# Expert layer: bias products in runs of four, three PSUM bank pairs for the mixed weights, two banks for the applied products

**Profile.** The page is one execution under the profiler, slowest core; times in us unless marked ns, Lnnn a source line. Parts: engine busy times, 40 slices in busy tenths (PEclk is TensorE's granted clock), DMA queues, the critical chain, the costliest instruction groups (busy, mean ns, idle before and its releaser), DMA issues. The chain is left out here.

```text
span 2523.4 us, 60898 instructions
## 1 busy us (share of the span) xinstructions
PE 2407.6 (95%) x24196; PEld 1494.0 (59%) x24196; DVE 1727.2 (68%) x3179; ACT 1190.3 (47%) x2482; POOL 1794.4 (71%) x1395
## 2 busy tenths in 40 slices
PE   5999999999999999999999999999989788889998
PEld 3666666666666666666666666666654222355555
DVE  5766666666666666666666666666656899867775
ACT  3344443444444444444444444434336688645654
POOL 5878787878788787878787787878740499755441
PEclk9999999999999999999999999999999899989999
DMA  7899999989899999999898998999963300057663
GB/s 205 174 192 182 193 186 182 187 185 195 177 195 181 188 186 189 186 177 200 177 197 181 187 187 185 189 180 194 200 121 88 72 1 1 1 116 133 127 122 80
DMA packets 1153020, 397.44 MB, mean 158 GB/s; under 512 B 1071264, under 2 KB 1123120, under 8 KB 1152608
## 3 DMA queue, kind: packets, MB, share of 16 engines
q1 hardware_dynamic: 1152736, 393.55, 78.9%
HBM read 124.97 MB, written 4.19 MB: 51 GB/s over the span
## 5 line engine op out<-in xcount | busy, mean ns | idle before, releaser
L606 PE MATMUL psum<-yN,hT 128*128 128x384 f16 x3072 | 776.0, 327 | 14.2 <-DMA lT<-xT 8.9
L607 PE MATMUL psum<-yN,lT 128*128 128x192 f16 x3072 | 754.2, 246 | 0.0
L590 PE MATMUL psum<-yT,Q 128*128 128x512 f16 (+2 forms) x4096 | 744.7, 334 | 0.0
L590 PEld LDWEIGHTS psum<-yT,Q 128*128 128x128 f16 x4096 | 377.2, 97 | 374.3 <-issue 87.7
L896 DVE TENSOR_REDUCE mx<-psum 128x1 f32<-128x801 f32 (+1 forms) x512 | 501.2, 987 | 83.8 <-PE psum L590 74.7
L546 POOL TENSOR_TENSOR pl<-prob,ph 128x1601 f16<-128x1601 f32 x128 | 414.1, 3235 | 169.6 <-DVE ph L905 132.4
L546 POOL TENSOR_TENSOR xT<-xT 128x1601 f16<-128x1601 f32 x128 | 413.2, 3228 | 167.9 <-DVE xT L905 106.5
L769 ACT ACTIVATE prob<-psum,nb 128x1601 f32<-128x1601 f32 x128 | 204.4, 1597 | 497.7 <-DVE nb L898 497.7
L769 ACT ACTIVATE xT<-psum,nb 128x1601 f32<-128x1601 f32 x128 | 204.4, 1597 | 496.2 <-DVE nb L898 490.6
L606 PEld LDWEIGHTS psum<-yN,hT 128*128 128x128 f16 x3072 | 300.9, 98 | 207.5 <-issue 17.4
L905 DVE CAST xT<-xT 128x1601 f16<-128x1601 f32 x128 | 155.1, 1211 | 222.8 <-ACT xT L769 222.8
(11 more groups left out here) (211 smaller groups left out, 3359.2 us busy)
## 6 DMA issues: line engine op xcount, KB each, us to landing
stage<-in_ctxN SPq DMA_DIRECT2D x96, 384.0 KB
wnat<-in_WF SPq DMA_DIRECT2D x31, 512.0 KB, 4.7
stage<-in_ctxT SPq DMA_DIRECT2D x32, 400.5 KB
stage<-in_ctxT SPq DMA_DIRECT2D x64, 200.2 KB
stage<-in_ctxT SPq DMA_DIRECT2D x32, 400.0 KB
stage<-in_ctxT SPq DMA_DIRECT2D x64, 200.0 KB
OT<-Oh SPq DMA_TRANSPOSE x256, 3.0
stage<-in_ctxR SPq DMA_DIRECT2D x64, 48.8 KB
```

The lines of the kernel that those rows point to most:

```text
L590: ins = pe.matmul(psS[:, lo:hi], Q[p % 2][:, q, b, tt * P:(tt + 1) * P], yT[b][:, y, lo:hi], start=False, stop=(n == 3))
L606: pe.matmul(psO[:, 0:2 * CTX], hT[G % 2][:, n, :], yN[b][:, n, :], start=(n == 0), stop=False)
L607: pe.matmul(psO[:, 0:CTX], lT[G % 2][:, n, :], yN[b][:, n, 0:CTX], start=False, stop=False)
```

**Starting point.**

| what | value |
|---|---|
| time, median of 3 (lowest to highest) | 2523.7 us (2522.49 to 2523.91) |
| the profiled execution, its own time | 2525.2 us |
| its span | 2523.4 us |
| PE busy in the span | 2407.6 us (95%) |
| DVE / ACT / POOL busy | 68% / 47% / 71% |
| 2260 to 2300 us, PE / DVE / ACT / POOL busy | 39.84 / 26.70 / 23.47 / 19.75 us |
| 2380 to 2420 us, the same | 38.00 / 30.26 / 24.04 / 20.46 us |
| DMA share in these two stretches | 0.87 / 0.63 |
| L1866, bias products, 96x128 f16, x128 | 29.4 us busy, mean 230 ns |
| L1871, first layer applied, 128x128 f32, x2048 | 83.7 us busy |
| L1900, second layer applied, 128x256 f32, x1024 | 68.7 us busy |
| L1973 / L1941, copies of mixed weights, x128 each | 156.5 / 131.0 us busy |

**Task.**

```python
def _L0_ffn_ref(hidden_states, gW1, gb1, gW2, gb2, eW1, eb1, eW2, eb2):
    x = jnp.transpose(hidden_states, (1, 0, 2))          # 64 x 32 x 256 here
    h = jax.nn.relu(jnp.einsum('bsh,oh->bso', x, gW1) + gb1)
    gate = jnp.einsum('bsh,eh->bse', h, gW2) + gb2
    g = gate.mean(axis=1)
    W1 = jnp.einsum('be,eoi->boi', g, eW1)               # mixed weights, 64 x 1024 x 256
    b1 = g @ eb1
    W2 = jnp.einsum('be,eoi->boi', g, eW2)
    b2 = g @ eb2
    y = jax.nn.relu(jnp.einsum('bsi,boi->bso', x, W1) + b1[:, None, :])
    y = jnp.einsum('bsi,boi->bso', y, W2) + b2[:, None, :]
    return jnp.transpose(y, (1, 0, 2))
```

**Modification.** The bias products of a bank (four `q`) are issued together ahead of the first of its applied products, and only the first of the four starts the bank anew. Mixing goes through three pairs of banks (0 to 5) in turn; ScalarE always copies the first pair of a step, VectorE the second, and in the even halves from the second on, in every second step, ScalarE also copies the lower half (one bank) of VectorE's pair. The applied products have banks 6 and 7 alone, so a bank is used again after two uses instead of four. The transposes stand one step later, ahead of the step's applied products. The diff in full:

```diff
@@ -1737,8 +1737,8 @@
         g_step = sem("g_step")
         g_rows = sem("g_rows")
         mixed = [sem(f"mixed{i}") for i in range(2)]
-        kept_even = sem("kept_even")
-        kept_odd = sem("kept_odd")
+        kept_near = sem("kept_near")
+        kept_far, kept_part = sem("kept_far"), sem("kept_part")
 
         def load_natural(sp, st):
             ob, q = divmod(st, 4)
@@ -1774,20 +1774,40 @@
         QUADS = [range(2 * k, 2 * k + 2) for k in range(8)]
         block = ctx.enter_context(nc.Block())
 
-        def mix_psum(n):
-            return psum[:, 1024 * (n % 2):1024 * (n % 2) + 1024]
+        def slot(n, pair):
+
+            return (2 * n + pair) % 3
 
         def apply_bank(n):
-            return bank(psum, 4 + n % 4)
-
-        def mixed_out(st, u):
-            s, cols = st % 4, slice(16 * u, 16 * u + 16)
+            return bank(psum, 6 + n % 2)
+
+        UPPER, LOWER, BOTH = slice(0, 4), slice(4, 8), slice(0, 8)
+
+        def mixed_out(n, pair, part):
+            st, v = divmod(n, 4)
+            s, lo = st % 4, 16 * (2 * v + pair) + 2 * part.start
+            cols = slice(lo, lo + 2 * (part.stop - part.start))
             if s < 2:
                 return W1[s][:, :, cols].rearrange("p t (g a) -> p t g a", a=2)
-            return W2[:, :, (s - 2) * P + 16 * u:(s - 2) * P + 16 * u + 16].rearrange("p t (g a) -> p t g a", a=2)
-
-        def mixed_in(n):
-            return mix_psum(n).rearrange("p (g t a) -> p t g a", g=8, a=2)
+            return W2[:, :, (s - 2) * P + cols.start:(s - 2) * P + cols.stop].rearrange("p t (g a) -> p t g a", a=2)
+
+        def mixed_in(n, pair, part):
+            lo = 1024 * slot(n, pair) + P * part.start
+            return psum[:, lo:lo + P * (part.stop - part.start)].rearrange("p (g t a) -> p t g a", t=T, a=2)
+
+        def shared(n):
+
+            return n >= 8 and n // 8 % 2 == 0 and n % 2 == 1
+
+        def parts(n):
+
+            return sum(shared(m) for m in range(n))
+
+        def wait_far(pe, n):
+
+            pe.wait_ge(kept_far, n)
+            if parts(n):
+                pe.wait_ge(kept_part, parts(n))
 
         @block.sync
         def _(sp):
@@ -1834,42 +1854,45 @@
                     h, g = divmod(i, 2)
                     for q in (2 * pair, 2 * pair + 1):
                         r = slice(32 * q, 32 * q + 32)
-                        ins = pe.matmul(bank(psum, q)[:, P * h:P * h + P], tiles[st % 3][h][r, v, :],
+                        ins = pe.matmul(bank(psum, 2 * slot(n, pair) + q % 2)[:, P * h:P * h + P], tiles[st % 3][h][r, v, :],
                                         Gbd[g][r, :, :].rearrange("p t a -> p (t a)"), start=(g == 0), stop=(g == 1))
                     if i == 7:
                         ins.then_inc(mixed[pair], 1)
 
-
-                early = 2 * (n % 2)
+                if n >= 2:
+                    wait_far(pe, n - 1)
+                step(0, 0)
                 if n:
-                    pe.wait_ge(kept_even, n)
-                for i in range(early):
-                    step(i, 0)
-                if n:
-                    pe.wait_ge(kept_odd, n)
+                    pe.wait_ge(kept_near, n)
                 for i in range(8):
-                    if i + early < 8:
-                        step(i + early, 0)
+                    if i + 1 < 8:
+                        step(i + 1, 0)
                     step(i, 1)
+
+            def bias1(ob, G):
+                if ob == G == 0:
+                    pe.wait_ge(g_rows, 3)
+                    pe.wait_ge(eb_done, 5)
+                if G >= 2:
+                    pe.wait_ge(h_kept, 4 * ob + G - 1)
+                elif ob:
+                    pe.wait_ge(added, 8 * (ob - 1) + 6 + G + 1)
+                for r in range(4):
+                    q = 4 * G + r
+                    pe.matmul(apply_bank(G)[:, r * P:(r + 1) * P], Gexp[0:96, 4 * q:4 * q + 4, :].rearrange("p t b -> p (t b)"),
+                              eb1s[0:96, ob * P:(ob + 1) * P], start=(r == 0), stop=False)
 
             def apply1(ob, q):
                 G, r = divmod(q, 4)
-                if ob == q == 0:
-                    pe.wait_ge(g_rows, 3)
-                    pe.wait_ge(eb_done, 5)
                 if q == 0:
-                    pe.wait_ge(kept_even, 16 * ob + 8)
-                    pe.wait_ge(kept_odd, 16 * ob + 8)
-                if r == 0 and ob:
-                    pe.wait_ge(added, 8 * (ob - 1) + 4 + G + 1)
+                    pe.wait_ge(kept_near, 16 * ob + 8)
+                    wait_far(pe, 16 * ob + 8)
                 ps = apply_bank(G)[:, r * P:(r + 1) * P]
-                pe.matmul(ps, Gexp[0:96, 4 * q:4 * q + 4, :].rearrange("p t b -> p (t b)"), eb1s[0:96, ob * P:(ob + 1) * P],
-                          start=True, stop=False)
                 for k in range(2):
                     for j in range(4):
                         t = 4 * q + j
                         ins = pe.matmul(ps[32 * j:32 * j + 32, :], xT[:, k, t * B:(t + 1) * B], W1[k][:, t, :],
-                                        start=False, stop=(k == 1))
+                                        start=False, stop=(r == 3 and k == 1))
                 if r == 3:
                     ins.then_inc(h_done, 1)
 
@@ -1882,16 +1905,16 @@
             def apply2(ob, q):
                 Q, r = divmod(q, 2)
                 if q == 0:
-                    pe.wait_ge(kept_even, 16 * ob + 16)
-                    pe.wait_ge(kept_odd, 16 * ob + 16)
+                    pe.wait_ge(kept_near, 16 * ob + 16)
+                    wait_far(pe, 16 * ob + 16)
                 if q % 4 == 0:
                     pe.wait_ge(h_kept, 4 * ob + q // 4 + 1)
                 if r == 0:
-                    if Q < 4:
-                        pe.wait_ge(h_kept, 4 * ob + Q + 1)
+                    if Q < 2:
+                        pe.wait_ge(h_kept, 4 * ob + 2 + Q + 1)
                     else:
-                        pe.wait_ge(added, 8 * ob + Q - 4 + 1)
-                ps = apply_bank(4 + Q)[:, r * C:(r + 1) * C]
+                        pe.wait_ge(added, 8 * ob + Q - 2 + 1)
+                ps = apply_bank(Q)[:, r * C:(r + 1) * C]
                 if ob == 0:
                     pe.matmul(ps, Gexp[0:96, 4 * q:4 * q + 4, :].rearrange("p t b -> p (t b)"), eb2s[0:96, :],
                               start=True, stop=False)
@@ -1922,10 +1945,12 @@
                         keep_clock(3 if k % 2 == 0 else 5)
 
                     if second:
+                        if k in (3, 5, 7):
+                            turn(ob, k // 2 - 1)
+                        if k in (0, 1, 4, 6):
+                            bias1(ob, (k + 1) // 2)
                         for q in QUADS[k]:
                             apply1(ob, q)
-                        if k in (2, 4, 6):
-                            turn(ob, k // 2 - 1)
                     elif ob:
                         if k == 0:
                             turn(ob - 1, 3)
@@ -1936,10 +1961,12 @@
         def _(act):
             def keep_mixed(st, v):
 
-                pair = v % 2
-                act.wait_ge(mixed[pair], 4 * st + v + 1)
-                act.activation(mixed_out(st, 2 * v + pair), mixed_in(pair), ACT.Copy)\
-                   .then_inc(kept_odd if pair else kept_even, 1)
+                n = 4 * st + v
+                act.wait_ge(mixed[0], n + 1)
+                act.activation(mixed_out(n, 0, BOTH), mixed_in(n, 0, BOTH), ACT.Copy).then_inc(kept_near, 1)
+                if shared(n):
+                    act.wait_ge(mixed[1], n + 1)
+                    act.activation(mixed_out(n, 1, LOWER), mixed_in(n, 1, LOWER), ACT.Copy).then_inc(kept_part, 1)
 
             def keep_pre(ob, G):
                 act.wait_ge(h_done, 4 * ob + G + 1)
@@ -1968,16 +1995,17 @@
         @block.vector
         def _(dve):
             def keep_mixed(st, v):
-                pair = 1 - v % 2
-                dve.wait_ge(mixed[pair], 4 * st + v + 1)
-                dve.tensor_copy(mixed_out(st, 2 * v + pair), mixed_in(pair)).then_inc(kept_odd if pair else kept_even, 1)
+                n = 4 * st + v
+                part = UPPER if shared(n) else BOTH
+                dve.wait_ge(mixed[1], n + 1)
+                dve.tensor_copy(mixed_out(n, 1, part), mixed_in(n, 1, part)).then_inc(kept_far, 1)
 
             def add(ob, Q):
                 dve.wait_ge(u_done, 8 * ob + Q + 1)
                 if ob:
                     dve.wait_ge(added, 8 * (ob - 1) + Q + 1)
                 x = X[:, 2 * Q:2 * Q + 2, :].rearrange("p q c -> p (q c)")
-                dve.tensor_tensor(x, apply_bank(4 + Q), x, ALU.add).then_inc(added, 1)
+                dve.tensor_tensor(x, apply_bank(Q), x, ALU.add).then_inc(added, 1)
 
             def bias_rows(n):
                 if n == 0:
```

**Outcome.** The edit saved 0.58% of the run time.

The changed kernel takes 2509.5 us (median of 4, 2508.24 to 2512.99) against 2523.8 us before: 14.3 us less, ratio 0.9942 with a 95% interval of 0.9929 to 0.9955. The profiled execution took 2512.99 us itself. The part ahead of the expert layer, which the change does not touch, was 4.8 us longer in it (the first mixing product starts at 2228.3 us, before at 2223.5 us). This part varies: in the six traces of this study the first mixing product starts between 2220.8 and 2229.2 us. The layer alone, from there to the end of the span, went from 299.9 to 282.9 us, 17.0 us less.

A forecast was written before the change was run, and what follows sets the result against it. In the expert layer PE was taken to bound odd halves and VectorE even ones. Savings of 10.5, 6.5 and 10 us, less about 1 us for two applied banks, gave 26 us less: 2498 us, range 2489 to 2511.

The forecast's parts named there:

- Fewer changes of tile form in the halves that apply the first layer: Expert layer, PE-bound halves: bias products in runs of four save 10.5 us, applied groups side by side 6.5 us.
- bias products in runs: PE-bound halves: three of four changes of tile form go, 96 times 0.11 us, 10.5 us.
- applied products side by side: PE-bound halves: two groups of applied products stand together, 0.1 us for each of 64 steps, 6.5 us.
- The halves that apply the second layer bound by VectorE: Even halves: VectorE's 1.91 us a step falls, PE then about 1.7 us; six halves of eight steps gain 10 us.
- Two applied banks cost about 1 us: Last half, additions barely in time: two applied banks instead of four cost perhaps 1 us.
- The feared case: Bias runs and second-layer pairs wait for ScalarE or VectorE: 0.68 us in 50 steps, 34 us, 2532 us; slower given 0.04.
- the sum itself: Whole kernel: the terms for the expert layer add up to 26 us less, 2498 us.

**Why the prediction came true only in part.**

The forecast was 2498 us (2489 to 2511) for 26 us less; the time is 2509.5 us, 14.3 us less, inside the range, near its slow end. The range held, but nothing in the forecast spoke of what used it up. **The main cause of the measured outcome:** the change removes 26 to 28 us of TensorE's work and waits in the expert layer, and TensorE, now faster, waits about 11 us more for its own instructions, whose loading is late beside the traffic of the expert weights. With that traffic left out, the kernels before and after took 2519.4 and 2493.9 us, 25.5 us apart.

- **Fewer changes of tile form in the halves that apply the first layer: right.** I forecast 10.5 us for the bias products in runs and 6.5 us for applied products side by side, 17 us. Without disturbance such a half went from 18.06 us to 15.84 or 15.96 us (read in the changed kernel without weight traffic), 2.1 to 2.2 us in each of eight, 17 to 18 us. Four bias products take 0.33 us instead of 0.64 us. Two groups of applied products side by side saved 0.15 us a step, where I had counted 0.1 us, from rows of the second layer.
- **The halves that apply the second layer bound by VectorE: right.** I forecast 1.9 to 1.7 us a step and 10 us in six halves. The step is 1.68 to 1.74 us; a half fell from 15.92 to 14.09 us, 11.0 us in six.
- **Two applied banks cost about 1 us: right.** In the last half, which only applies, TensorE's row of 128 products grew from 7.11 to 7.84 us. The feared case, in which bias runs and second-layer pairs wait for ScalarE or VectorE throughout (2532 us), did not occur: without weight traffic the waits for ScalarE sum to 1.8 us in 230 us, and those for VectorE do not appear.
- **The step that failed: the sum itself.** It took for granted that TensorE would run at the speed that engines and banks allow, and had no term for the supply of instructions. Over 237 us of the layer, gaps at the borders of blocks of 256 instructions grew by 12.2 us with the traffic (3.2 to 15.4 us) and by 0.9 us without it. The traces agree: without the traffic the change made the layer 27.6 us shorter, with it 17.0 us, 10.6 us apart. (The whole kernel gained 14.3 us in the medians; the part ahead of the layer, which varies by several us between executions, is in that number.) The sign was to be seen before: the trace had waits on "issue" of up to 0.73 us in the middle of runs of like products, at just these places, in a layer where DMA was 70% busy.
- **How the loss arises.** A block must arrive while the one ahead of it runs. In the changed kernel the instruction packet starts a median 1.51 us after the border, moves for 1.1 us, and where TensorE had to wait it went on 1.3 to 1.65 us after the packet's end: about 4.0 us together (an estimate from these medians), in the worst block 6.1 us. The block ahead would last 3.96 us at the median if nothing held it up. In the kernel before the same sum is about 3.7 us against 4.63 us, and in the changed kernel without the traffic about 3.2 us against 3.96 us. So the faster kernel has no slack left for a packet that starts late.
- **Not only the pace.** The two parts of the change, each alone, made the layer about equally short (291.4 and 290.5 us in the traces). With the bias products in runs alone, the DMA share of 2260 to 2490 us stayed at 0.71 (before 0.70) and the packets' median start at 1.25 us (before 1.26). With the new banks and ScalarE's share alone they rose to 0.81 and 1.55 us, as in the whole change (0.80 and 1.51). The bytes hardly differ, 123 to 128 GB/s in all four; the weight traffic's packets of 256 bytes took longer, a mean 30.5 ns with the new banks alone and 29.8 ns in the whole change, against 26.4 before and 27.0 with the bias runs alone. So the new banks go with a later fetch at the same pace, as far as one trace of each kernel tells. What in them does it is not shown.
- **The two parts of the change are not independent.** The bias runs alone gained 8.0 us: with two pairs of mixing banks TensorE then waits 11.9 us for VectorE's copies (before 6.2 us). The banks and ScalarE's share alone gained 8.6 us. Their sum, 16.6 us, happens to lie near the 14.3 us of both together, but for different reasons: together they free 26 to 28 us and lose about 11 us to the fetch.

The Trainium skill, "Runtime: NRT & Kernel Launch", section "Instruction fetch mechanics", says that an engine's instructions come in blocks of 16 KiB, 256 instructions, each fetched by a DMA queue of the sequencer's own while the current one runs. The trace agrees: 191 packets of 16 KB for 49,056 instructions of TensorE. The same section says of such a border that its cost is "mostly hidden". Here the measurement decides otherwise: 3.2 us of gaps before, 15.4 us after, 1.8 us at the worst single border.

What stays open: why the transfers' packets take longer with the new banks; which of the two kinds of weight traffic, the loads or the transposing DMAs, delays the instruction packets more; and whether fewer instructions for the same work would win the 11 us back. None of the three was tried.

**What to carry to other kernels.**

Where TensorE runs many short products (here 256 instructions in about 4 us) beside heavy DMA traffic, the supply of instructions can be a bound of its own. Look in the profile before for idle time put down to "issue" in the middle of runs of like products, check whether these places repeat every 256 instructions of the engine, and give it a term in the sum: compare the time of 256 instructions with what the fetch takes from border to border (here about 4.0 us at the median). It grows as the engine gets faster. To see the size of it, leave the competing transfers out and compare. And two edits of one stage should be costed together: the bias runs alone gained 8.0 us of the 17 to 18 us that they free, since TensorE then ran into VectorE's copies, and paid in full only together with the new banks.

**What the runs showed of the hardware that was not expected.**

- TensorE stopped for up to 1.8 us at borders of 256 instructions. At all 15 gaps of 0.4 us or more (2253 to 2490 us, after) it went on 1.3 to 1.65 us after the end of the 16 KB instruction packet.
- Heavy traffic alone did not do it. In the first 1900 us of the changed kernel the DMA share was 0.93, higher than in the layer; but a block of 256 instructions lasted a median 15.7 us there, and its packet started a median 0.65 us ahead of the border.
- The packet itself took about 1 us with and without other traffic (median 1.08 and 1.04 us, at most 2.4 and 1.4 us). What traffic changed above all is its start: a median 1.51 us after the border with a DMA share of 0.80, and 0.73 us with 0.02.
- At the same pace the share of busy DMA time was 0.71 in one kernel and 0.81 in another, with 123 and 126 GB/s: packets of 256 bytes took a mean 27.0 and 30.5 ns. A higher share was not more data.
- The granted clock was 1.00 in 2260 to 2490 us, in the changed kernel and without the traffic alike, so the gaps did not go with a lower clock.
